# Expert weights prepared one expert at a time inside the end of the graph stage, and token lists built in rounds of 16 graphs with wide VectorE operations

### What is the reference?

```python
x = x + relu(norm_adj @ (layernorm(x) @ W.T + b))
xn = (xt - mu) * rsqrt(var + LN_EPS)
logits = xn @ Wr + br
top_p, top_idx = top_k(softmax(logits), 2)
weights = top_p / top_p.sum(axis=-1, keepdims=True)
xe = xn[None] * ln_g[:, None] + ln_b[:, None]
h = gelu(einsum('end,edh->enh', xe, W1) + b1[:, None])
y = einsum('enh,ehd->end', h, W2) + b2[:, None]
x = x + (weights[:, :, None] * sel).sum(axis=1)
```

### What was edited?

Where the whole of W1 and then of W2 was scaled, rounded and subtracted after the graph stage, each expert now goes through by itself from step 34 of the graph stage's 40 on, with every engine a step behind the one that feeds it. PE makes the product of W1 and a second product, 64·W2 minus its high half, in PSUM; ScalarE writes three halves, VectorE the fourth, GpSimd none. Loads of the weights are issued two steps earlier, b1 goes in as two fp16 rows, and the small preparations of ScalarE go from ahead of the graph stage into its steps 3 and 5. In the lists, VectorE's one-hot columns of 16 graphs come from two operations on a tile in which the 16 graphs lie innermost; ScalarE makes the steps of 10 graphs and VectorE those of 6 in one operation. PE reads these tiles with a stride.

```diff
-DVE_STEP = 5
+ACT_HI = 10
...
-    ACT_STEPS = WB - WB // DVE_STEP
+    DVE_HI = WB - ACT_HI
...
-        iota_lo = sb("iota_lo", [P, P], F16)
+        iota_lo = sb("iota_lo", [P, P, WB], F16)
+        iota_ge = sb("iota_ge", [P, LISTS + 1, DVE_HI], F16)
         iota_hi = sb("iota_hi", [P, LISTS + 1], F16)
-        number = sb("number", [P, WB])
+        number = sb("number", [P, WB], F16)
...
-        w_s = sb("w_s", [P, E, H])
-        b1_in = w_s[0:1, :, :].rearrange("p e h -> p (e h)")
+        b1_in = sb("b1_in", [40, H])
+        b1_hl = sb("b1_hl", [40, H], F16)
...
-        lo_hot = sb("lo_hot", [P, 8, P], F16)
-        hi_step = sb("hi_step", [P, 8, LISTS + 1], F16)
+        lo_h = sb("lo_h", [P, B], F16)
+        hi_h = sb("hi_h", [P, B], F16)
...
+            lo_hot = sb("lo_hot", [P, 2, P, WB], F16, where=early)
+            hi_step = sb("hi_step", [P, 2, ACT_HI, LISTS + 1], F16, where=early)
+            hi_ge = sb("hi_ge", [P, 2, LISTS + 1, DVE_HI], F16, where=early)
...
+        W_LOAD, W_STEP = UNITS - 2, UNITS + 2
...
-                if isinstance(t.i, int) and 0 <= t.unit(0)[0] - UNITS < 4:
-                    experts_weights(t.unit(0)[0] - UNITS)
+                if isinstance(t.i, int) and 0 <= t.unit(0)[0] - W_LOAD < 4:
+                    experts_weights(t.unit(0)[0] - W_LOAD)
...
-            for n, (high, low) in enumerate(((W1H, W1L), (W2H, W2L))):
-                ge(pool, scaled_ok, E)
-                ge(pool, high_ok, n)
-                pool.tensor_tensor(wts[:, :, low:low + H], w_s[:, :, :], wts[:, :, high:high + H],
-                                   ALU.subtract).then_inc(low_ok, 1)
...
-            act.wait_ge(mix_ok, 1)
-            for e in range(E):
-                last = act.activation(mix[:, e, :], lean[:, :], ACT.Copy, scale=lnT[:, e:e + 1])
-            last.then_inc(mix_ok, 1)
-            act.wait_ge(mix_ok, 2)
-            act.activation(mix[:, :, P - 1], lnT[:, E:2 * E], ACT.Copy).then_inc(mix_ok, 1)
-            act.wait_ge(small_ld, 16 * SMALL)
-            act.wait_ge(lean_ok, LEAN)
-            act.activation(b2_h[32:33], b2_in[32:33], ACT.Copy, scale=WSCALE)
-            act.activation(wts[0:1, :, B2:WPE], b2_in[0:1], ACT.Copy, scale=WSCALE).then_inc(b2_ok, 1)
+            def small_weights():
+                act.wait_ge(mix_ok, 1)
+                for e in range(E):
+                    last = act.activation(mix[:, e, :], lean[:, :], ACT.Copy, scale=lnT[:, e:e + 1])
+                last.then_inc(mix_ok, 1)
+                act.activation(minus_h[:, :], ident[:, :], ACT.Copy, scale=-1.0)
+                act.activation(ident_w[:, :], ident[:, :], ACT.Copy, scale=WSCALE)
+                act.wait_ge(mix_ok, 2)
+                act.activation(mix[:, :, P - 1], lnT[:, E:2 * E], ACT.Copy).then_inc(mix_ok, 1)
+
+            def small_biases():
+                act.wait_ge(small_ld, 16 * SMALL)
+                act.wait_ge(lean_ok, LEAN)
+                act.activation(b1_hl[0:E, :], b1_in[0:E, :], ACT.Copy, scale=WSCALE).then_inc(b1_ok, 1)
+                act.activation(b1_hl[32:32 + E, :], b1_in[32:32 + E, :], ACT.Copy, scale=WSCALE).then_inc(b1_ok, 1)
+                act.activation(b2_h[32:33], b2_in[32:33], ACT.Copy, scale=WSCALE)
+                act.activation(wts[0:1, :, B2:WPE], b2_in[0:1], ACT.Copy, scale=WSCALE).then_inc(b2_ok, 1)
...
+                if isinstance(t.i, int) and t.unit(0)[0] == 3:
+                    small_biases()
+                if isinstance(t.i, int) and t.unit(0)[0] == 5:
+                    small_weights()
+                if isinstance(t.i, int) and t.unit(0)[0] >= W_STEP - 1:
+                    halves(t.unit(0)[0] - W_STEP)
+
+            def halves(k):
+                if 0 <= k + 1 < E:
+                    if (k + 1) % (E // 2) == 0:
+                        act.wait_ge(w2_ld[(k + 1) // (E // 2)], 16)
+                    act.activation(wts[:, k + 1, W2H:W2H + H], w2_f[:, k + 1, :], ACT.Copy,
+                                   scale=WSCALE).then_inc(w2h_ok, 1)
+                if 0 <= k - 1 < E:
+                    act.wait_ge(mix_ps, k)
+                    act.activation(wts[:, k - 1, W1H:W1H + H], bank[(k - 1) % 3], ACT.Copy).then_inc(w1h_ok, 1)
+                    act.wait_ge(w2_ps, k)
+                    act.activation(wts[:, k - 1, W2L:W2L + H], bank[4 + (k - 1) % 2], ACT.Copy).then_inc(w2l_ok, 1)
...
-            for e in range(E):
-                act.wait_ge(mix_ps, e + 1)
-                act.activation(w_s[:, e, :], bank[6 + e % 2], ACT.Copy)
-                last = act.activation(wts[:, e, W1H:W1H + H], bank[6 + e % 2], ACT.Copy)
-                last.then_inc(scaled_ok, 1)
+            for k in range(UNITS + 7 - W_STEP, E + 1):
+                halves(k)
             act.wait_ge(gap_ok, 1)
             act.activation(sm["e"][:, :], sm["t1"][:, :], ACT.Exp).then_inc(exp_ok, 1)
-            act.wait_ge(low_ok, 1)
-            for half in w2_ld:
-                act.wait_ge(half, 16)
-            act.activation(w_s[:, :, :], w2_f[:, :, :], ACT.Copy, scale=WSCALE).then_inc(scaled_ok, 1)
-            act.wait_ge(scaled_ok, E + 1)
-            act.activation(wts[:, :, W2H:W2H + H], w_s[:, :, :], ACT.Copy).then_inc(high_ok, 1)
             act.wait_ge(slot_ok, 1)
-            def steps_of_round(n):
-                for c in range(WB):
-                    if c % DVE_STEP != DVE_STEP - 1:
-                        if c >= 8 or not isinstance(n, int):
-                            act.wait_ge(acc_ps, WB * n + (c - 7))
-                        act.activation(hi_step[:, c % 8], iota_hi[:, :], ACT.Sign,
-                                       bias=sm["step_bias"][:, bass.ds(WB * n + c, 1)]).then_inc(step_ok, 1)
-            steps_of_round(0)
-            with act.Fori(1, ROUNDS) as n:
-                steps_of_round(n)
+            for n in range(ROUNDS):
+                for c in range(ACT_HI):
+                    ge(act, acc_ps, WB * (n - 2) + c + 1)
+                    act.activation(hi_step[:, n % 2, c], iota_hi[:, :], ACT.Sign,
+                                   bias=sm["step_bias"][:, WB * n + c:WB * n + c + 1]).then_inc(step_ok, 1)
...
+                if isinstance(t.i, int) and t.unit(0)[0] >= W_STEP:
+                    products(t.unit(0)[0] - W_STEP)
+
+            def products(e):
+                if e == 0:
+                    pe.wait_ge(mix_ok, 3)
+                    pe.wait_ge(b1_ok, 3)
+                if e % (E // 2) == 0:
+                    pe.wait_ge(w1_ld[e // (E // 2)], 16)
+                if e < 2:
+                    pe.wait_ge(adjT_ok, UNITS)
+                if e == 2:
+                    pe.wait_ge(agg_ok, UNITS)
+                ge(pe, w1l_ok, e - 2)
+                pe.matmul(bank[e % 3], mix[:, e, :], w1_f[:, e, :], start=True, stop=False)
+                pe.matmul(bank[e % 3], b1_row[:, e, :], b1_hl[:, :], start=False, stop=True).then_inc(mix_ps, 1)
+                pe.wait_ge(w2h_ok, e + 1)
+                if e < 2:
+                    pe.wait_ge(relu_ok, UNITS - 1 + e)
+                ge(pe, w2l_ok, e - 1)
+                pe.matmul(bank[4 + e % 2], ident_w[:, :], w2_f[:, e, :], start=True, stop=False)
+                pe.matmul(bank[4 + e % 2], minus_h[:, :], wts[:, e, W2H:W2H + H], start=False,
+                          stop=True).then_inc(w2_ps, 1)
...
-            for half in w1_ld:
-                pe.wait_ge(half, 16)
-            pe.wait_ge(mix_ok, 3)
+            for n in range(UNITS + 8 - W_STEP, E):
+                products(n)
             pe.wait_ge(lg_ok, UNITS)
-            for e in range(E):
-                ge(pe, scaled_ok, e - 1)
-                pe.matmul(bank[6 + e % 2], mix[:, e, :], w1_f[:, e, :], start=True, stop=False)
-                pe.matmul(bank[6 + e % 2], last_row[:, :], b1_in[:, e * H:(e + 1) * H], start=False,
-                          stop=True).then_inc(mix_ps, 1)
...
-            with pe.Fori(0, ROUNDS // 2) as n2:
-                for half in range(2):
-                    n = 2 * n2 + half
-                    pe.wait_ge(acc_used, n + 1)
-                    for c in range(WB):
-                        pe.wait_ge(hot_ok, WB * n + (c + 1))
-                        if c % DVE_STEP != DVE_STEP - 1:
-                            pe.wait_ge(step_ok, ACT_STEPS * n + (c - c // DVE_STEP + 1))
-                        pe.matmul(bank[3 + half][:, 0:LISTS + 1], lo_hot[:, c % 8], hi_step[:, c % 8],
-                                  start=(c == 0), stop=(c == WB - 1)).then_inc(acc_ps, 1)
+            for n in range(ROUNDS):
+                pe.wait_ge(acc_used, n + 1)
+                pe.wait_ge(hot_ok, n + 1)
+                for c in range(WB):
+                    if c < ACT_HI:
+                        pe.wait_ge(step_ok, ACT_HI * n + c + 1)
+                    hi = hi_step[:, n % 2, c] if c < ACT_HI else hi_ge[:, n % 2, :, c - ACT_HI]
+                    pe.matmul(bank[3 + n % 2][:, 0:LISTS + 1], lo_hot[:, n % 2, :, c], hi,
```

(104 more changed lines are left out.)

### What did one profiled run look like?

One profiled execution on the slowest core, in us unless ns is written; L12 is line 12 of the kernel. 1 busy time (PEld: TensorE's weight loads), 2 busy tenths in 40 slices (PEclk: granted clock), 3 DMA queues, 4 the chain that ended last, 5 costly groups with the idle time before them and its releaser, 6 DMA issues.

```text
span 776.4 us, 25467 instructions
## 1 busy us (share of the span) xinstructions
PE 661.8 (85%) x9131; PEld 602.8 (78%) x9131; DVE 568.9 (73%) x1838; ACT 557.8 (72%) x1025; POOL 493.1 (64%) x426
## 2 busy tenths in 40 slices
PE   2777877777950297799999999999999999999996
PEld 1667776776210133699999999999999999999996
DVE  5789898986639999566766766766766766766764
ACT  5999898993213096577777777777777777777774
POOL 5688787877036401567767767777677677677653
PEclk9999999996555555799999999999999999999999
DMA  6277776778000690222222222222222222222220
GB/s 168 81 202 208 201 219 177 221 231 251 0 1 0 4 4 7 67 70 70 70 70 69 69 70 66 69 70 67 69 72 68 66 70 69 67 72 68 61 37 2
DMA packets 82321, 68.36 MB, mean 88 GB/s; under 512 B 23809, under 2 KB 73111, under 8 KB 82215
## 3 DMA queue, kind: packets, MB, share of 16 engines
q1 hardware_dynamic: 69202, 37.89, 21.1%
q0 software_dynamic: 12400, 28.90, 14.0%
q10 hardware_dynamic: 614, 0.11, 0.1%
HBM read 41.55 MB, written 27.07 MB: 88 GB/s over the span
## 4 chain that ended last, share of the span: by engine, by line
PE 70%; ACT 11%; DVE 8%; DMA 5%; issue 4%; SPq 1%; ACTq 1%; POOL 0%; POOLq 0%; DVEq 0%
PE banks L746 55%; DMA adj_in<-in_adj 4%; ACT xd L535 3%; PE banks L715 3%; PE banks L753 2%; ACT relu L548 2%; PE banks L693 2%; PE banks L694 2%; ACT pair_rows L561 2%; PE banks L672 1%; PE banks L664 1%; DVE r_t L922 1%; ACT adjT L542 1%; DVE row_count L936 1%; DVE rank L934 1%
## 5 line engine op out<-in xcount | busy, mean ns | idle before, releaser
L1051 DVE TENSOR_TENSOR hid_l<-banks,hid_h 128x1024 f16<-128x1024 f32 x155 | 189.8, 1225 | 135.0 <-ACT banks L625 135.0
L746 PE MATMUL banks<-xh,wts 128*128 128x128 f16 x2480 | 234.8, 220 | 3.5 <-DVE xl L1031 3.5
L623 ACT ACTIVATE hid_h<-banks 128x1024 f16<-128x1024 f32 x155 | 158.9, 1025 | 105.6 <-PE banks L746 105.6
L746 PE MATMUL banks<-wts,hid_h 128*128 x2480 | 233.0, 219 | 0.0
L746 PE MATMUL banks<-wts,hid_l 128*128 x1240 | 223.7, 219 | 0.0
L480 POOL DMA_INDIRECT out<-result,list_i x155 | 157.0, 1013 | 101.8 <-DVE result L1042 101.5
L472 POOL DMA_INDIRECT tile_row<-token_rows,list_i x155 | 159.4, 1028 | 92.5 <-issue 92.5
L746 PE MATMUL banks<-xl,wts 128*128 128x128 f16 x1240 | 217.3, 220 | 0.0
L746 PEld LDWEIGHTS banks<-xh,wts 128*128 x2480 | 198.3, 98 | 4.1 <-DVE xl L1031 4.1
L746 PEld LDWEIGHTS banks<-wts,hid_h 128*128 128x128 f16 x2480 | 190.5, 98 | 1.8
L625 ACT ACTIVATE banks<-banks 128x1024 f32<-128x1024 f32 x155 | 156.2, 1008 | 4.9
(11 more groups left out here) (179 smaller groups left out, 1021.4 us busy)
## 6 DMA issues: line engine op xcount, KB each, us to landing
token_rows<-pair_rows SPq DMA_DIRECT2D x32, 512.0 KB, 4.1
x_in<-in_x SPq DMA_DIRECT2D x32, 256.0 KB, 3.9
adj_in<-in_adj SPq DMA_DIRECT2D x32, 256.0 KB, 4.2
tile_row<-token_rows,list_i POOLq DMA_INDIRECT x155, 2.9
out<-result,list_i POOLq DMA_INDIRECT x155, 2.3
w_f<-in_w SPq DMA_DIRECT2D x2, 1024.0 KB, 7.5
token_rows<-wab SPq DMA_DIRECT2D x1, 128.0 KB, 22.8
gnn_w_in<-in_gnn_w ACTq DMA_DIRECT2D x1, 64.0 KB, 3.1
```

The lines of the kernel that those rows point to most:

```text
L623: act.activation(hid_h[:, u % 3], z, ACT.Gelu, scale=1.0 / WSCALE).then_inc(hh_ok, 1)
L746: last = pe.matmul(out, stationary, moving, start=start, stop=stop)
L1051: dve.tensor_tensor(hid_l[:, u % 3], z_u, hid_h[:, u % 3], ALU.subtract).then_inc(hl_ok, 1)
```

### What were the times without the change?

| what | value |
|---|---|
| time, median of 3 | 777.04 us (776.77 to 777.5) |
| the profiled execution | 778.16 us, its span 776.4 us |
| PE busy | 661.8 us (85%) |
| DVE busy | 568.9 us (73%) |
| ACT busy | 557.8 us (72%) |
| POOL busy | 493.1 us (64%) |
| chain that ended last | PE 70%, ACT 11%, DVE 8%, DMA 5%, issue 4% |

### What happened to the run time?

New time over old: 0.9679, so faster.

The kernel after took 752.03 us (median of 4, 749.85 to 756.1) against 777.27 us: a ratio of 0.9679 (95% interval 0.9633 to 0.9725), 25 us less. Each time is the median of a kernel's executions, and a ratio compares the fast executions alone, so it need not be the quotient of the two times. The profiled execution took 749.85 us, the shortest of the four; its span is 748.1 us against 776.4 us.

The account below looks back on a forecast made before the run. VectorE's routing, much of it waiting for the weights, was taken to set the time between last logits and lists. Routing, drain and lists summed to 777 − 32 + 5 + 1 = 751 us, range 743 to 768.

Parts of the forecast that it names:

- The wait for ScalarE: Routing before L922: VectorE stands 18.6 us while ScalarE reaches the exponential only behind PE's W1 products; the change removes this.
- The held operations: Routing, L922 and L936: GpSimd's two 10 us subtractions seem to hold VectorE; about 7.5 and 7.4 us go away.
- The drain's clock: Last six graph-stage steps: with weight products in the gap PE's clock stays up, steps of some 4.2 us.
- The drain's delay: Last six graph-stage steps: added products bring the last logits about 5 us later, some 20 at half clock.
- The lists: List stage: PE's 16 products stay near 4 us a round at half clock; no gain, perhaps 1 us lost.
- the main term: Last logits to first list operation: VectorE's wait, held operations and a bias operation go, low halves come: about 32 us less.
- The forecast's fear: Lists: PE reads strided one-hot columns at half pace, 32 us more; with a fallen drain clock 799 us; slower 0.03.

### Why was the prediction right, and where a term was wrong?

The forecast was 751 us and 752.03 were measured. The main cause is that VectorE's routing between the last logits and the lists no longer waits for the weights: 77.6 us became 45.5 in the profiled executions, 32 less, as forecast.

- **The wait for ScalarE, right.** The forecast read that ScalarE reached the exponential only behind eight W1 products at half clock, so that VectorE stood 18.6 us. In the kernel after it stands there no more. With the same products put behind the graph stage instead of into its last steps, routing took 59.3 us and the kernel 762.61 us, ratio 0.9809 to the kernel before instead of 0.9679. Not all of that is the place: in that run TensorE also stood 6.67 us for a bank that was freed late and went on at half clock, and without this the place would be worth about 5 us of routing, by an estimate from its rows. How the 18.6 us divide between the place and the cheaper product (b1 as fp16 rows, 2.5 us an expert at half clock instead of 4.0) no run shows.
- **The held operations, right, and shown.** Two VectorE operations on small tiles took 7.8 and 7.7 us, and the forecast laid it to GpSimd's two subtractions. With these subtractions replaced by fills in the kernel before, the two took 0.23 and 0.25 us and the stretch from the last logits to the lists 62.5 us instead of 77.6, while the 18.6 us of waiting stayed; the kernel took 762.62 us, ratio 0.9751. The Trainium skill, "GPSIMD Engine Reference", section 1 Specifications, says that GpSimd's SBUF interfaces are shared with VectorE, with contention for VectorE instructions in a 2-port mode or with two SBUF inputs. The traces agree in that VectorE's small operations, which read one tensor each, were held for the rest of a subtraction; in which mode they ran no trace shows.
- **The drain's clock, right.** The forecast was that the weight products in the last steps keep the clock up. It was 1.00 from 172 to 204 us, and a step with an expert's products took 3.76 us; without the products it was 0.50, and a step took 3.57 us. The Trainium skill, "TensorE: Matmul & The Clock Gate", Part 1, says that activity releases the throttle; in the drain the trace agrees. In the kernel before the clock stayed at 0.50 from 192.6 to 224.7 us, though TensorE was busy for 32.07 of these 32.10 us, with the W1 products and one-row fp32 products of b1 by turns.
- **The drain's delay, mis-sized: +5 forecast, +11.1 measured.** The forecast charged the products with it and nothing else. They cost 1.7 us: from the last aggregation to the last logits 23.1 us pass with them, and 21.4 both in the kernel before and with the products put behind the stage. The other 9.4 us were lost ahead of them. The larger part came with the loads of W1 and W2, issued two steps earlier, which the forecast left out: unit 31's adjacency was waited for 4.81 us (1.24 before), TensorE's clock fell to 0.51 behind that pause, and the delay grew from 3.8 us at unit 30 to 9.4 at the last aggregation. With the loads issued later the last aggregation came 5.1 us sooner, but ScalarE then waited 8.49 us for W2, and the kernel took 753.55 us. What made the 3.8 us stays open: with ScalarE's setup put back ahead of the stage the kernel took 751.15 us, no measurable difference, and three traces of the graph stage of before lie 4.1 us apart at its end.
- **The lists, wrong: +1 forecast, −7.3 measured.** The forecast held that PE's 16 products of a round stay near 4 us at half clock. They took 2.75 us at the same half clock when their operands were ready. The 4 us had been read from a stage in which VectorE and ScalarE fed PE one column at a time; PE's busy time of 32.00 of 34 us was filled out by that feeding and was not PE's own pace. The rounds follow VectorE and ScalarE, both busy without a gap before and after: a round took about 4.3 us and now takes 3.06. With the new lists alone the kernel took 769.05 us, ratio 0.989, and the stage 27.5 us.

The mechanism of the main term was right, but that the sum came within about 1 us is luck: the errors of two terms, +6.1 and −8.3 us, nearly cancel. In the profiled executions −32.1 + 11.1 − 7.3 gives −28.3 (spans 776.4 and 748.1 us), against −26 forecast. The medians differ by 25.2 us; the profiled execution of the kernel after was its shortest, and no trace shows where the others lost their 1 to 6 us.

### What carries over to other kernels?

Preparation that a serial stretch waits for can be nearly free in the drain of the pipeline in front of it, if it gives TensorE work there: one expert's products, 2.45 us of TensorE at full clock, cost about 0.3 us in the drain (1.7 us for the six steps up to the last logits), since the clock they kept up made the rest of the step faster. A VectorE operation that takes thirty times as long as its neighbours is to be looked for on GpSimd's time line. A busy share near 95% does not make an engine the pace-setter of a stage: take its pitch from a place where its operands lie ready. When work is moved back to test what its place is worth, what frees its buffers has to move with it, or the run measures a wait of its own.

### What did the runs show of the hardware?

The hold between VectorE and GpSimd works in both directions. In the kernel after, GpSimd's small operations meet VectorE's scan of 128x3584 elements, which runs from 224.62 for 7.76 us. GpSimd's time line:

```profile
224.97 7.65 POOL L466 TENSOR_TENSOR r_t<-r_first,r_w 128x128 f32<-128x128 f32 x1
232.58 0.45 POOL L467 TENSOR_TENSOR r_t<-r_first,r_w 128x128 f32<-128x128 f32 x1
```

Two operations of one shape take 7.65 and 0.45 us, and the first ends within 0.3 us of the scan's end. Nothing waits for it here. In the kernel before, the second subtraction started inside that scan and took 12.31 us instead of the first one's 7.92; it ended 7.7 us after the scan did, as if it had only run from there, and the next VectorE operation ended with it.

Products whose stationary operand is read with a step of 32 bytes between columns ran at 2.75 us for 16, at half clock. Their weight loads are put at 153 to 164 ns each, against 104 ns for packed columns in the kernel before, also at half clock. The forecast's fear that such reads halve PE's pace in the lists did not come true.
